# Shorter edge preparation, another order of loads, and a later table fill in a graph layer with linear attention and routed experts

## What was changed

The edge loads are three-part loads into padded buffers before; after, the last group is read from the last 2048 edges, so that it overlaps the group before it, and `twice` moves the block number of those edges that stand twice out of the way. The `dst` edges and the weights are loaded from ScalarE's queue, the `src` edges from SyncE's. The preparation works on the integers directly, with fewer intermediate buffers, and its minimum, maximum and window indices move to step 53 of the loop. The low parts of the weights on GpSimd move from ahead of the loop to its step 1, the sum of the biases behind it, and two waits of TensorE to where their data are first used. The fill of `tokens_in` with `nobody` is issued behind the attention's last pair.

```diff
@@ -23,6 +23,8 @@
+LAST = (NG - 1) * GC
+TWICE = NG * GE - E
@@ -54,7 +56,7 @@
-def run_mixed(eng, stages, peel):
+def run_mixed(eng, stages, peel, once={}):
@@ -62,8 +64,10 @@
+        if step in once:
+            once[step]()
+    assert all(not peel <= step < peel + 2 * turns for step in once)
@@ -192,8 +197,8 @@
-        src_i, dst_i, bi = (prep_buffer(n, I32) for n in ("src_i", "dst_i", "bi"))
-        sf, df, tf, bf, tile_f, valid = (prep_buffer(n) for n in ("sf", "df", "tf", "bf", "tile_f", "valid"))
+        src_i, dst_i, nb_i, blk_i = (prep_buffer(n, I32) for n in ("src_i", "dst_i", "nb_i", "blk_i"))
+        tile_f, half_f, first_d = (prep_buffer(n) for n in ("tile_f", "half_f", "first_d"))
@@ -341,13 +346,15 @@
+        def load_windows(eng, t, w):
+            eng.dma_start(t[:, 0:LAST].rearrange("p (g c) -> p g c", c=GC),
+                          w[0:(NG - 1) * GE].rearrange("(g p c) -> p g c", p=128, c=GC)).then_inc(r_ld, 16)
+            eng.dma_start(t[:, LAST:EC], w[E - GE:E].rearrange("(p c) -> p c", c=GC)).then_inc(r_ld, 16)
...
-            sp.wait_ge(r_pad, 2)
-            load_edges(sp, src_i, dst_i, r_ld)
-            for k, w in enumerate((wkv, wyz)):
-                sp.dma_start(w_raw[:, k], w.rearrange("(c p) o -> p c o", p=128)).then_inc(s_wr, 16)
-            sp.dma_start(wq_raw[:], wq.rearrange("(c p) o -> p c o", p=128)).then_inc(s_wr, 16)
+            load_windows(sp, src_i, src)
@@ -357,21 +364,18 @@
-            sp.wait_ge(r_pad, 4)
+            def store_y(s, par):
+
+                sp.wait_ge(a_y, s + 1)
+                sp.dma_start(y_v[:, bass.ds(s, 1), :], yz[:, par:par + 1, 0:D]).then_inc(y_out[par], 16)
+
+            run(sp, NS, [(0, store_y)])
+            for k in range(2):
+                sp.wait_ge(y_out[k], 16 * NS // 2)
+            sp.wait_ge(v_at, G)
             for k in range(2):
...
-
-            def store_y(s, par):
-
-                sp.wait_ge(a_y, s + 1)
-                sp.dma_start(y_v[:, bass.ds(s, 1), :], yz[:, par:par + 1, 0:D]).then_inc(y_out[par], 16)
-
-            run(sp, NS, [(0, store_y)])
-            sp.wait_ge(z_out, 32)
-            for k in range(2):
-                sp.wait_ge(y_out[k], 16 * NS // 2)
-            sp.wait_ge(v_at, G)
             fast = sp.value_load(fits[0:1, 0:1], min_val=0, max_val=1)
@@ -394,9 +398,8 @@
-            gp.memset(src_i[:], -1).then_inc(r_pad, 1)
-            gp.memset(dst_i[:], 0).then_inc(r_pad, 1)
...
+            gp.memset(twice[:], 0.0).then_inc(r_pad, 1)
@@ -411,10 +414,12 @@
-                                           (iota_i, [[1, NI], [0, GC]], 0, 0), (pcol, [[1, 1]], 0, 1)):
+                                           (iota_i, [[1, NI], [0, GC]], -NI, 0), (pcol, [[1, 1]], 1, 1)):
...
-            gp.wait_ge(r_pad, 3)
+            gp.wait_ge(r_pad, 2)
+            gp.affine_select(out=twice[:], in_=twice[:], compare_op=ALU.is_ge, fill=1000.0, base=-TWICE,
+                             pattern=[[1, GC]], channel_multiplier=GC).then_inc(q_c, 1)
@@ -460,18 +465,21 @@
-            for k, (h, l, w) in enumerate(((wkv_h, wkv_l, w_raw[:, 0]), (wyz_h, wyz_l, w_raw[:, 1]), (wq_h, wq_l, wq_raw[:]))):
-                gp.wait_ge(a_wh, k + 1)
-                gp.tensor_tensor(l, w, h.bitcast(F32), ALU.subtract).then_inc(p_wl, 1)
+            def low_weights():
+
+                for k, (h, l, w) in enumerate(((wkv_h, wkv_l, w_raw[:, 0]), (wyz_h, wyz_l, w_raw[:, 1]), (wq_h, wq_l, wq_raw[:]))):
+                    gp.wait_ge(a_wh, k + 1)
+                    gp.tensor_tensor(l, w, h.bitcast(F32), ALU.subtract).then_inc(p_wl, 1)
+
+            run_mixed(gp, [(AHEAD, NS, of_pair(root1)), (0, NG, values), (AHEAD + 4, NS, add_root), (AHEAD + 4, NS, add_exponents)], AHEAD + 7,
+                      {1: low_weights})
             gp.wait_ge(s_w, 32)
...
             gp.wait_ge(v_bias, 2)
-            run_mixed(gp, [(AHEAD, NS, of_pair(root1)), (0, NG, values), (AHEAD + 4, NS, add_root), (AHEAD + 4, NS, add_exponents)], AHEAD + 7)
             for k in range(2):
                 gp.wait_ge(y_out[k], 16 * NS // 2)
-            gp.wait_ge(z_out, 32)
             gp.wait_ge(r_fit, 1)
@@ -668,6 +676,10 @@
+            load_windows(act, dst_i, dst)
+            for k, w in enumerate((wkv, wyz)):
+                act.dma_start(w_raw[:, k], w.rearrange("(c p) o -> p c o", p=128)).then_inc(s_wr, 16)
+            act.dma_start(wq_raw[:], wq.rearrange("(c p) o -> p c o", p=128)).then_inc(s_wr, 16)
@@ -750,9 +762,9 @@
-            pe.wait_ge(q_c, 14)
+            pe.wait_ge(q_c, 15)
...
-            pe.matmul(ps[:, 4, 0:NG], ones_f[0:1, :], df[0:1, :].rearrange("p (g c) -> p g c", c=GC)[:, :, 0:1].rearrange("p g a -> p (g a)"),
+            pe.matmul(ps[:, 4, 0:NG], ones_f[0:1, :], first_d[0:1, 0:NG],
@@ -793,6 +805,8 @@
                 pe.wait_ge(v_xl, s + 1)
+                if isinstance(s, int) and s == 0:
+                    pe.wait_ge(p_wl, 3)
                 wait(pe, v_kf, s - 1)
@@ -804,14 +818,14 @@
                 pe.wait_ge(a_v, s + 1)
+                if isinstance(s, int) and s == 0:
+                    pe.wait_ge(s_id, 4)
                 for c in range(2):
...
-            pe.wait_ge(s_id, 4)
-            pe.wait_ge(p_wl, 3)
             run_mixed(pe, [(2, NG, route), (AHEAD + 5, NS, context), (AHEAD + 3, NS, kvyz), (AHEAD + 2, NS, tr), (0, NG, ranks)], AHEAD + 7)
@@ -1024,37 +1038,29 @@
-            v.wait_ge(r_ld, 96)
-            then(v.tensor_copy(df[:], dst_i[:]))
-            then(v.tensor_copy(sf[:], src_i[:]))
-            then(v.tensor_scalar(tf[:], sf[:], -(NS - 1) / 2, 1.0 / NS, ALU.add, ALU.mult))
-            then(v.tensor_copy(bi[:], tf[:]))
-            then(v.tensor_copy(bf[:], bi[:]))
-            then(v.scalar_tensor_tensor(tile_f[:], bf[:], -float(NS), sf[:], ALU.mult, ALU.add))
-            then(v.tensor_scalar(tf[:], tile_f[:], 0.5, -0.25, ALU.mult, ALU.add))
-            then(v.tensor_copy(bi[:], tf[:]))
-            then(v.tensor_copy(blk[:], bi[:]))
-            then(v.scalar_tensor_tensor(tf[:], blk[:], -2.0, tile_f[:], ALU.mult, ALU.add))
-            then(v.scalar_tensor_tensor(tf[:], tf[:], 128.0, bf[:], ALU.mult, ALU.add))
-            then(v.tensor_scalar(vs[:], tf[:], 1.0, None, ALU.add))
-            then(v.tensor_scalar(valid[:], sf[:], 0.0, None, ALU.is_ge))
-            then(v.tensor_scalar(tf[:], valid[:], -1000.0, 1000.0, ALU.mult, ALU.add))
-            then(v.tensor_tensor(blk[:], blk[:], tf[:], ALU.add))
+            v.wait_ge(r_ld, 64)
+            then(v.tensor_copy(first_d[0:1, 0:NG], dst_i[0:1, :].rearrange("p (g c) -> p g c", c=GC)[:, :, 0:1].rearrange("p g a -> p (g a)")))
+            then(v.tensor_scalar(nb_i[:], src_i[:], (NS + 1) / 2, 1.0 / NS, ALU.add, ALU.mult))
+            then(v.scalar_tensor_tensor(tile_f[:], nb_i[:], -float(NS), src_i[:], ALU.mult, ALU.add))
+            then(v.tensor_scalar(blk_i[:], tile_f[:], 0.5, -0.25, ALU.mult, ALU.add))
+            then(v.tensor_copy(blk[:], blk_i[:]))
+            then(v.scalar_tensor_tensor(half_f[:], blk_i[:], -2.0, tile_f[:], ALU.mult, ALU.add))
+            then(v.scalar_tensor_tensor(vs[:], half_f[:], 128.0, nb_i[:], ALU.mult, ALU.add))
+            v.wait_ge(q_c, 15)
+            then(v.tensor_tensor(blk[:, LAST:EC], blk[:, LAST:EC], twice[:], ALU.add))
...
-            then(v.tensor_copy(base_f[:], ps[:, 4, 0:NG]))
-            then(v.tensor_tensor(tf[:].rearrange("p (g c) -> p g c", c=GC), df[:].rearrange("p (g c) -> p g c", c=GC),
+            then(v.tensor_scalar(base_f[:], ps[:, 4, 0:NG], -1.0, None, ALU.add))
+            then(v.tensor_tensor(vd[:].rearrange("p (g c) -> p g c", c=GC), dst_i[:].rearrange("p (g c) -> p g c", c=GC),
...
-            then(v.tensor_scalar(vd[:], tf[:], 1.0, None, ALU.add))
-            then(v.tensor_tensor(tf[:], tf[:], valid[:], ALU.mult))
-            then(v.tensor_reduce(top[:, 0:1], tf[:], mybir.AxisListType.X, ALU.max))
-            then(v.tensor_reduce(top[:, 1:2], tf[:], mybir.AxisListType.X, ALU.min))
-            then(v.tensor_scalar(win_f[:], base_f[:], pcol[:, 0:1], float(N - 1), ALU.add, ALU.min))
-            then(v.tensor_copy(window_ix[:], win_f[:]))
-            v.wait_ge(q_c, 14)
+            def windows():
+                then(v.tensor_reduce(top[:, 0:1], vd[:], mybir.AxisListType.X, ALU.max))
+                then(v.tensor_reduce(top[:, 1:2], vd[:], mybir.AxisListType.X, ALU.min))
+                then(v.tensor_scalar(win_f[:], base_f[:], pcol[:, 0:1], float(N - 1), ALU.add, ALU.min))
+                then(v.tensor_copy(window_ix[:], win_f[:]))
@@ -1128,12 +1134,13 @@
-                          (AHEAD + 3, NS, xt_low), (0, NG, hot_block), (1, NG, sum_rank), (AHEAD + 4, NS, keys), (0, NG, count_own), (1, NG, hot_rank)], AHEAD + 7)
+                          (AHEAD + 3, NS, xt_low), (0, NG, hot_block), (1, NG, sum_rank), (AHEAD + 4, NS, keys), (0, NG, count_own), (1, NG, hot_rank)],
+                      AHEAD + 7, {NG + 1: windows})
...
```

(14 more changed lines are left out.)

## What the kernel has to compute

```python
N, D, E = 6250, 256, 106250      # nodes, width, edges (sorted by dst)
edge_index = stack([src, dst])
xn = layernorm(x)
# graph part: _gnn(xn): gathers by dst, sums by src
mean = segment_sum(xn[dst], src, N) / maximum(count(src), 1)
gnn  = xn @ W1.T + b1 + mean @ W2.T + b2
# linear attention, 8 heads of 32
q, k, v = heads(xn @ Wq.T), heads(xn @ Wkv.T)
q, k = elu(q) + 1, elu(k) + 1
attn = (q @ (k.T @ v)) / maximum(q . sum(k), 1e-6)
x = x + gnn + (merge(attn) @ Wproj.T + bproj)
# 32 experts, one per token: argmax of the router's logits
xf = layernorm(x); e = argmax(xf @ router_w.T + router_b)
x = x + relu(relu(xf @ W1[e] + b1[e]) @ W2[e] + b2[e])
```

## Where the time went without the edit

| | before |
|---|---|
| median of 3 runs | 1443.35 us |
| profiled execution, its own time | 1447.08 us |
| its span | 1445.1 us |
| PE busy | 1313.0 us (91%) |
| DVE busy | 1170.8 us (81%) |
| ACT busy | 676.0 us (47%) |
| POOL busy | 623.2 us (43%) |
| granted TensorE clock, mean | 0.969 |

### One profiled run, no edit

One profiled execution on the slowest core, in us unless ns is written; L12 is line 12 of the kernel. 1 busy time (PEld: TensorE's weight loads), 2 busy tenths in 40 slices (PEclk: granted clock), 3 DMA queues, 4 the chain that ended last, 5 costly groups with the idle time before them and its releaser, 6 DMA issues.

```text
span 1445.1 us, 34565 instructions
## 1 busy us (share of the span) xinstructions
PE 1313.0 (91%) x9990; PEld 1182.3 (82%) x9990; DVE 1170.8 (81%) x4223; ACT 676.0 (47%) x1458; POOL 623.2 (43%) x726
## 2 busy tenths in 40 slices
PE   0659999999888899999999999999999999985995
PEld 0458888888666799999999999999999999984773
DVE  5959999999698978888888877888888877763773
ACT  1235555555322744444444444444444444432773
POOL 5548888888576502222222222222222222223776
PEclk9979999999989999999999999999999999995997
DMA  9950000000032000000000000000000000043661
GB/s 188 247 136 18 21 21 21 21 18 21 29 102 76 2 1 9 7 7 7 7 7 11 11 7 7 7 7 7 7 7 7 14 7 7 7 107 102 189 177 40
DMA packets 61952, 61.44 MB, mean 43 GB/s; under 512 B 22598, under 2 KB 56350, under 8 KB 61721
## 3 DMA queue, kind: packets, MB, share of 16 engines
q1 hardware_dynamic: 49178, 41.20, 11.7%
q0 software_dynamic: 12736, 19.80, 4.6%
HBM read 30.97 MB, written 34.04 MB: 45 GB/s over the span
## 4 chain that ended last, share of the span: by engine, by line
PE 63%; DVE 22%; issue 9%; DMA 2%; DVEq 1%; POOL 1%; SPq 1%; ACT 0%; POOLq 0%; ACTq 0%
PE ps L875 21%; PE ps L876 20%; PE ps L865 9%; DVE ohr L1092 7%; PE ps L1002 3%; PE ps L1011 3%; DMA y_table<-yz 2%; PE ps L992 2%; PE ps L789 1%; DVE ohs L1219 1%; DVE x_sb L1231 1%; DVE den L1172 1%; DVE oht L1218 1%; DVE nm L1114 1%; DVE kf L1127 1%
## 5 line engine op out<-in xcount | busy, mean ns | idle before, releaser
L875 PE MATMUL ps<-y_hi,cnt_T 128*126 128x258 f32 x2600 | 698.2, 302 | 7.5 <-DVE x_sb L1231 7.5
L876 PE MATMUL ps<-y_lo,cnt_T 128*126 128x256 f32 x2600 | 644.7, 281 | 0.0
L697 ACT CAST cnt_T<-ps 128x512 fp32r<-128x512 f32 x650 | 379.4, 588 | 418.8 <-PE ps L865 415.8
L875 PEld LDWEIGHTS ps<-y_hi,cnt_T 128*126 128x126 f32 x2600 | 488.5, 188 | 16.9 <-DVE x_sb L1231 10.4
L876 PEld LDWEIGHTS ps<-y_lo,cnt_T 128*126 128x126 f32 x2600 | 486.9, 187 | 0.0
L1219 DVE TENSOR_SCALAR ohs<-iota_b,cols 128x256 bf16<-128x256 bf16 x1300 | 389.4, 300 | 0.0
L1218 DVE TENSOR_SCALAR oht<-iota_b,cols 128x128 bf16<-128x128 bf16 x1300 | 338.3, 261 | 7.8 <-PE ps L865 2.0
L865 PE MATMUL ps<-ohs,oht 128*128 128x256 bf16 x1300 | 250.7, 277 | 8.6 <-DVE ohs L1219 7.0
L558 POOL TENSOR_SCALAR fve<-x_sb 125x1 f32<-125x1 f32 x50 | 13.8, 276 | 323.9 <-DVE x_sb L1246 316.2
L460 POOL TENSOR_TENSOR vals<-ohI,vds 128x800 bf16<-128x800 bf16 x52 | 106.4, 2045 | 56.9 <-DVE ohI L1064 48.1
L865 PEld LDWEIGHTS ps<-ohs,oht 128*128 128x128 bf16 x1300 | 79.5, 98 | 39.7 <-DVE ohs L1219 12.9
(11 more groups left out here) (203 smaller groups left out, 2047.9 us busy)
## 6 DMA issues: line engine op xcount, KB each, us to landing
tokens_in<-nobody SPq DMA_DIRECT2D x2, 5200.0 KB, 39.4
xs<-tokens_in SPq DMA_DIRECT2D x40, 260.0 KB, 3.3
y_table<-yz SPq DMA_DIRECT2D x50, 125.0 KB
x_sb<-in_x SPq DMA_DIRECT2D x1, 4928.0 KB
y_raw<-in_w SPq DMA_DIRECT2D x1, 2088.1 KB
y_raw<-in_w SPq DMA_DIRECT2D x1, 2048.0 KB
out<-ys,xs POOLq DMA_INDIRECT x80
y_raw<-y_table,window_ix POOLq DMA_INDIRECT x52, 2.8
```

What stands on the lines that cost most here:

```text
L697: act.copy(cnt_T[par][:].rearrange("p t h n -> p (t h n)"), ps[:, par, :]).then_inc(a_cn, 1)
L875: pe.matmul(ps[0:NB + 1, 2 + h, 0:D + 2], w, y_hi[:, g, :], start=(first and t == 0), stop=False)
L876: mm = pe.matmul(ps[0:NB + 1, 2 + h, 0:D], w, y_lo[:, g, :], start=False, stop=(last and t == 1))
```

## On the chip

New time over old: 0.9827, so faster.

The changed kernel takes 1418.74 us (median of 4 runs, 1416.83 to 1419.39), the kernel before 1443.24 us (median of 4, 1441.61 to 1443.77): ratio 0.9827, 95% interval 0.9808 to 0.9845, 24.5 us less.

What follows compares the result with a forecast made beforehand. VectorE alone was taken as the path ahead of the block loop, then its idle behind y stores queued after the fill. 16.5 + 16 - 4 - 2.5 - 1 = 25 us gained, so 1418 us; range 1407 to 1428.

Steps and rivals of the forecast that it cites:

- the stall of VectorE at 77 us: Block loop: VectorE's 14.6 us idle, from y stores queued behind 10.4 MB of table fill, goes; 15 to 17 us gained.
- the preparation's gain: Ahead of the block loop: 23 dependent VectorE operations, 22.5 us, become nine and a small copy; 16 to 17 us gained.
- its rival: Late fill takes 80 us, root and router wait some 35 us, early stall stays; about 1450 us; slower was given 0.03.
- That rival's 80 us for the fill: Behind the attention: the late fill takes 80 us, as it did beside other traffic.
- The nine operations and the copy: VectorE's preparation ahead of the loop: 6.4 us by the durations of their forms, some 6.8 with the gaps.
- Slow forms: VectorE's preparation: operations of 3.05, 3.05 and 1.53 us beside GpSimd's low parts; about 1 us expected for each such form.
- the 1 us for an earlier landing of the edges: Start of the kernel: dropping the memsets and using two queues lands the edges perhaps 1 us earlier.
- What is given back at the start: First loop steps: three low parts, 7.9 us on GpSimd, delay the root and slow VectorE; 3 to 5 us lost.
- The window operations: End of the loop, where VectorE is full: the moved window operations return and cost 2.5 us.
- The late fill: Starts near 466 us, needs 42 us, first reader of z_out after about 505 us; 0 to 2 us lost.

## Looking back

### Why the prediction was right in its sum, and which of its steps missed

**The main cause.** Of the measured 24.5 us (1443.24 to 1418.74), the largest part hangs on the fill of the token table, as the prediction said: it expected the stall of VectorE at 77 us to go with the fill, 15 to 17 us. Before, 10.4 MB of fill stood in SyncE's DMA queue ahead of the y stores; ScalarE waited 16.1 us for the first store, and VectorE 14.6 us behind it at 77 us. With the fill alone moved behind the attention the kernel took 1430.0 us where the kernel before took 1444.18. With the fill kept early but issued from ScalarE's queue it took 1430.09, and the trace shows the first store's 0.12 MB moving from 68 to 71 us in the midst of the fill's packets, with 1.3 MB of the fill still to come. So a store in another queue doesn't wait for the fill, and in the fill's own queue it came last. This is how the Trainium skill, page "DMA: Bandwidth & Descriptors", section "Queues, rings and completion order", describes it: a DMA engine takes turns between the queues that have work and takes descriptors of one queue in ring order. The trace agrees, with that 0.12 MB. How much of the 14 us the order alone is worth stays open: in that kernel the fill was also issued 23 us earlier and was through 11 us earlier.

**The two halves need each other.** The prediction added the preparation's gain to the stall's. That holds only with both made: with the fill put back into its old place in the changed kernel, the time was 1439.8 us, 4.4 us under the kernel before, and the stall had grown to 21.5 us. A stall that ends when a queue has drained takes up what is saved ahead of it. With the fill late in both, the shorter preparation and the moved loads put the end of the attention at 429.18 us instead of 439.61, 10.4 us earlier, though the edges had by chance landed 1.4 us earlier in the other. The prediction didn't say that the gains depend on each other, nor did its rival, in which the stall stays and the late fill is slow. That rival's 80 us for the fill was a misreading as well: issued at 41.5 us, it was through at some 91.

**The shorter preparation** was forecast at 16 to 17 us and measured at 15.8: VectorE's first operation of the loop, `ohI`, starts at 20.84 instead of 36.65. The nine operations and the copy took 6.8 us to the last one's end, as the prediction had summed it from the forms. Slow forms fell as said: the two-input operations of 3.05 us took 1.02 to 1.03 with GpSimd idle beside them. The Trainium skill, page "SBUF — State Buffer", section "Who interferes with whom", has VectorE and GpSimd share one pair of ports under an exclusive lock. The trace agrees so far as it shows such operations at three times their length, and `ohr`, a two-input operation of the loop, at 3.29 us beside GpSimd's subtractions and at 1.19 without them. The step that failed here is the 1 us for an earlier landing of the edges: the `src` edges were issued 1.5 us earlier and the `dst` edges 6.2 us earlier, on two queues, and the last of them landed at 13.92 against 13.95 us. The loads of x and the biases, in SyncE's queue right behind the `src` edges, now share the engines with the `dst` edges; in the first 15 us the DMA moved 2.41 MB instead of 1.30. That this sharing is the cause is read from the traces; no run took those loads away, and the landing itself moved between 12.57 and 13.95 us in four profiles with the old edge loads.

**What is given back at the start**, where GpSimd's three subtractions for the low parts of the weights now run beside the loop's first steps, was forecast at 3 to 5 us. It came to 4.4 us at the fourth step against the kernel before, and to 3.5 at the eighth against the kernel with only the fill moved. With the low parts set to zero the stretch from the first to the eighth ohI took 41.9 us instead of 45.2; with them put ahead of the loop, 43.6.

**The window operations** (minimum, maximum and window indices, moved to step 53 of the loop) were forecast to cost 2.5 us at the loop's end, "where DVE is full". That step was wrong: at step 53 VectorE isn't full, and they cost under 1 us. The changed kernel's lead is 28.5 us at the ninth ohI, 28.7 at the loop's last kf (VectorE's last product for the keys) and 28.4 at the attention's last den (its last denominator); against the second profile of the kernel before it is 26.2, 26.1 and 25.4. VectorE's timeline before, and after:

```profile
386.17 0.42 DVE L1127 SCALAR_TENSOR_TENSOR kf<-ps,kx 125x256 f32<-125x256 f32 x1 [3.75 <-ACT kx L658]
```

```profile
353.59 1.01 DVE L1060 TENSOR_REDUCE top<-vds 128x1 f32<-128x832 bf16 x1
354.64 1.02 DVE L1061 TENSOR_REDUCE top<-vds 128x1 f32<-128x832 bf16 x1
355.69 0.25 DVE L1062 TENSOR_SCALAR win_f<-base_f,pcol 128x52 f32<-128x52 f32 x1
355.98 0.19 DVE L1063 CAST window_ix<-win_f 128x52 uint32<-128x52 f32 x1
357.46 0.42 DVE L1133 SCALAR_TENSOR_TENSOR kf<-ps,kx 125x256 f32<-125x256 f32 x1 [1.30 <-ACT kx L666]
```

In the kernel before, VectorE waited 3.75 us for ScalarE's kx ahead of the last kf; the four operations lie in that gap, of which 1.30 us are left.

**The late fill** was forecast to take 42 us and to lose 0 to 2 us; it took 38 and no engine waited for it. SyncE issues it at 437.58 us and DMA is busy with it until 476 or so. GpSimd's wait for it stands ahead of its first root behind the first block, and that root, at 484.94, came later than the fill's end for VectorE's sake. The windows, and the root's row:

```profile
429.00:479.00 50.00, 41.25 (x286) 34.99 (x285) 45.47 (x143) 32.09 (x81) 22.84 (x38) 0.97 0.83 221
479.00:500.00 21.00, 19.28 (x163) 18.19 (x162) 20.43 (x103) 9.25 (x16) 3.17 (x5) 1.00 0.01 2
```

```profile
484.94 0.24 POOL L566 TENSOR_SCALAR fve<-x_sb 125x1 f32<-125x1 f32 x1 [7.74 <-DVE x_sb L1253]
```

**The sum.** The forecast of 1418 us and the measured 1418.74 lie closer than the steps do. Put together from the two first traces, the terms give 15.8 + 17.0 - 4.4 = 28.4 us at the end of the attention, not the 25 of the forecast: 3.5 us of costs were forecast that didn't come. But the stall of the first trace was a long one; a second profile of the kernel before ends it 1.5 us earlier and stands 25.4 us behind the changed kernel at the end of the attention. The medians differ by 24.5. So two misses cancelled, costs that weren't there and a stall that was read from one long execution; that the sum came within 1 us of the measured time is luck.

### What to carry to other kernels

A bulk transfer that nobody needs soon doesn't belong in the queue whose small stores gate the pipeline: move it to a stretch where DMA is idle, or at least to another queue. Before valuing a shorter prologue, look for the next stall that ends at a fixed moment, since it will take the saving up: here all but 4.4 of 15.8 us. Then mend both or neither. Work that must go into a pipelined loop costs little in a step where its engine waits for another one: here 2.5 us of work cost under 1 us in a gap of 3.75. In the loop's first steps, where all engines wait for the first result, 7.8 us of GpSimd's work cost 3.5 to 4.4 us, partly because VectorE's operations ran slower beside it.

### What the runs showed of the hardware that was not expected

- Two hardware queues moved more than one: 333 and 306 GB/s from 20 to 60 us with the fill in ScalarE's queue beside the load of x in SyncE's, 238 and 233 with both in SyncE's queue one after the other, though the DMA engines' share was full (1.08 to 1.13) in both. The mix of transfers differs in these windows, and the late fill alone, in one queue, moved 280 GB/s from 438 to 476 us, so how much is due to the second queue stays open.
- Issuing the two 408 KB edge loads on two queues, with the second issued 6.2 us earlier, didn't land the later one earlier (13.92 against 13.95 us) while other loads moved up beside them.
- A stall costs more than its length: behind VectorE's and TensorE's idle of more than 14 us the granted clock was 0.62 for 8 us, and VectorE waited another 2.2 us for matmul pairs that mostly took 0.98 to 1.19 us instead of 0.62 to 0.71. In the second profile of the same kernel, behind 13 us of idle, the clock of the same 8 us was 0.83.
- GpSimd's root operation on 125x2 elements took 1.52 us in the changed kernel, beside VectorE's ohr, and 0.73 us in the kernel with the low parts set to zero.
